# A four-layer graph network on eight cores: adjacency loaded transposed, a fused mask and maximum, an earlier gate product and new engine orders

## The diff under test

The adjacency is also handed over transposed and loaded by one DMA, the last of the queue, straight into `adj_self`; the transposes on TensorE go, and the addition of (1 + eps) times the identity is done in place, on GpSimd for all four groups in the new orders. The second attention adds its mask and takes the negated minimum in one custom pass per graph; the leaky step moves to ScalarE, and the maximum is mended on a 128x4 tile (M1). From step 6 on the gated unit computes z\*h first and then h = z\*h - (z - 1)\*n. Warm-up products go from 12, 5, 4, 4 to 12, 5, 4, 4, 4, 4: PH:3, which stood near the end, moves to the start, PH:4 stands in the fill, and PH:5 between the third and fourth group's second attention. All four orders are new; the key rows of group 0 (KB:0) go from VectorE to GpSimd.

```diff
-WARM_UP = (12,5,4,4)
+WARM_UP = (12, 5, 4, 4, 4, 4)
 # tensor order
-        PH:0@0 PH:1@1 PH:2@0 PQ:0@2 HT:0,0@1 PB@0 PQ:1 PG:0@3 PG:1@4 KQ:0@2 PO@5 U:0@4,2 S:0@0,1 HT:0,1@3 PS@4 S:1@6,7 PW:0@2
+        PH:0@1 PB@4 PH:1@4 PH:2@4 PQ:0@6 PH:3@7 HT:0,0@2 PQ:1 PG:0@7 PG:1@4 KQ:0@2 PO@3 U:0@7,2 S:0@0,1 PS@4 HT:0,1@5 U:1@6,2
...
-        GH:20@1 GI:19@7 GI:20@2 GU:19@6 GU:20@3 XT:1@2 PH:3@7 XT:2@3 XT:3@2 XT:4@7
+        GR:18@4 T:19@1 GU:18@5 GI:18@0 AG:19@7 AG:20@1 GH:19@6 XT:1@3 GR:19@0 GR:20@4 GI:19@5 GU:19@0 GH:20@7 GU:20@2 GI:20@5
+        XT:2@3 XT:3@2 XT:4@1
 # vector order
-        LN:0,0 AL:0 AM:0 PK:1 LN:0,1 HT:0,0 PQ LN:0,2 PG:0 PG:1 KQ:0 KB:0,0 KB:0,1 S:0 S:1 PE PW:0 LN:0,3 SM:0 SM:1 PS
+        LN:0,0 PK:0 PK:1 HT:0,0 PQ LN:0,1 PG:0 PG:1 KQ:0 LN:0,2 AM:0 U:0,0 S:0 PS SM:0 HT:0,1 S:1 LK:1 U:1,1 E:0 SM:1 S:2
...
 # sync: the last load
+                sp.dma_start(adj_self[:, :, :].rearrange("p g (b j) -> p (g b) j", b=GB), adj_t.rearrange("b d n -> d b n"))\
+                    .then_inc(adj_t_loaded.sem, 16)
 # tensor
-                    elif kind == "ADJ":
...
-                        for b in range(GB):
-                            last = nc.tensor.transpose(bank_of(st)[:, cols(b)], adj_in[:, g, cols(b)], ident)
-                        last.then_inc(adjT_ready.sem, 1)
 # scalar
+                    elif kind == "L1":
+                        g = st[1]
+                        act.wait_ge(*e_masked.at(g))
+                        a.activation(e1_t[:, :], e1_t[:, :], ACT.Prelu, scale=-1.0, alpha=0.2).then_inc(e_leaky.sem, 1)
 # gpsimd
+                    elif kind == "ADJ":
+                        g = st[1]
+                        pool.wait_ge(*adj_t_loaded.at(0))
+                        pool.wait_ge(*eps_ready.at(1))
+                        p.tensor_tensor(four(adj_self[:, g, :]), four(adj_self[:, g, :]),
+                                        ident_eps[:, :].unsqueeze(1).broadcast_to([128, GB, N]), ALU.add)\
+                            .then_inc(adj_self_ready.sem("gpsimd"), 1)
 # vector, D1 and M1
-                        v.tensor_tensor(t, bank_of(st)[:, :], l1_mask[:, g, :], ALU.add).then_inc(e_masked.sem, 1)
+                        for b in range(GB):
+                            last = v.tensor_tensor_reduce(t[:, cols(b)], bank_of(st)[:, cols(b)], l1_mask[:, g, cols(b)],
+                                                          -1.0, 3e38, ALU.add, ALU.min, negmax1[:, b:b + 1])
+                        last.then_inc(e_masked.sem, 1)
+                    elif kind == "M1":
+                        g = st[1]
                         dve.wait_ge(*e_masked.at(g))
-                        v.scalar_tensor_tensor(t, t, 0.2, t, ALU.mult, ALU.max).then_inc(e_leaky.sem, 1)
-                        dve.wait_ge(*e_leaky.at(g))
-                        v.tensor_reduce(negmax1[:, :], four(t), AX.X, ALU.max, negate=True).then_inc(e_negmax.sem, 1)
+                        v.scalar_tensor_tensor(negmax1[:, :], negmax1[:, :], 0.2, negmax1[:, :], ALU.mult, ALU.min)\
+                            .then_inc(e_negmax.sem, 1)
 # DF, ZD and HW from step 6 on (VectorE's; DF and HW also on GpSimd)
+                            dve.wait_ge(*z_gate.at(s))
+                            v.tensor_tensor(diff_t[:, s % RD, part_of(s)], h, z_t[:, s % RZ, part_of(s)], ALU.mult)\
+                                .then_inc(diff.sem("vector"), 1)
...
-                            v.tensor_tensor(t, t, z_t[:, s % RZ, part_of(s)], ALU.mult).then_inc(zdiff.sem("vector"), 1)
+                            dve.wait_ge(*n_gate.at(s))
+                            v.scalar_tensor_tensor(n, z_t[:, s % RZ, part_of(s)], 1.0, n, ALU.subtract, ALU.mult)\
+                                .then_inc(zdiff.sem, 1)
...
-                            v.tensor_tensor(hs[:, g, part_of(s)], t, rn_t[:, s % RR, part_of(s)], ALU.add)\
+                            dve.wait_ge(*diff.at(s))
+                            v.tensor_tensor(hs[:, g, part_of(s)], t, rn_t[:, s % RR, part_of(s)], ALU.subtract)\
                                 .then_inc(h_new.sem("vector"), 1)
```

More of the change, by code:

```diff
@@ L127 @@
-        GU:14@3 GH:15@6 GR:15@4 GU:15@2 GI:15@3 GR:16@6 GI:16@7 T:17@3 GH:16@6 GH:17@2 AG:17@4 XT:0@3 GU:16@6 GU:17@7
-        T:18@6 GR:17@4 AG:18@5 GI:17@6 T:19@4 GH:18@0 GR:18@2 AG:19@1 GU:18@7 GI:18@6 AG:20@1 GH:19@0 GR:19@7 GR:20@6
-        GH:20@1 GI:19@7 GI:20@2 GU:19@6 GU:20@3 XT:1@2 PH:3@7 XT:2@3 XT:3@2 XT:4@7
+        PH:0@1 PB@4 PH:1@4 PH:2@4 PQ:0@6 PH:3@7 HT:0,0@2 PQ:1 PG:0@7 PG:1@4 KQ:0@2 PO@3 U:0@7,2 S:0@0,1 PS@4 HT:0,1@5 U:1@6,2
+        S:1@6,7 KQ:1@1 PW:0@7 S:2@4,5 U:2@6,3 HT:0,2@0 PT:0@5,2 U:3@1,6 S:3@3,4 PW:1@7 O:0@2 PH:4@5 S:4@3,4 PT:1@5,0 S:5@1,2
@@ new lines @@
+        KQ:2@6 PT:2@0,5 O:1@4 U:4@1,2 O:2@3 PT:3@0,4 PW:2@1 S:6@2,3 O:3@7 S:7@0,1 U:5@2,4 PT:4@5,6 U:6@7,0 S:8@5,6 PW:3@4
+        PT:5@0,3 PW:4@2 O:4@1 U:7@6,0 HT:1,0@7 HT:0,3@1 S:9@4,5 O:5@6 D1:0@0 V1:0@2 S:10@6,7 U:8@4,3 KQ:3@0 PT:6@5,7 PT:7@6,4
+        O:6@5 S:11@6,7 PT1:0@3 U:9@2,4 O1:0@0 PT:8@6,1 O:7@7 S:12@3,4 O:8@1 U:10@5,7 S:13@2,3 U:11@1,6 PT:9@4,0 U:12@5,2 O:9@4
+        PT:10@0,7 Z:0@1 PT:11@6,0 O:10@3 O:11@0 S:14@6,7 H:0@4,2 HT:1,1@1 U:13@3,0 PT:12@7,6 D1:1@1 PT:13@4,2 Y:0@7 S:15@4,5
@@ new lines @@
+        U:14@1,6 V1:1@2 O:12@0 HT:1,2@7 PT1:1@3 O:13@4 HT3:0@5 O1:1@2 AG:0@7 U:15@5,1 D1:2@3 GH:0@7 GR:0@2 PT:14@1,3 GI:0@4
+        V1:2@6 GU:0@7 PT1:2@1 O:14@2 O1:2@4 PT:15@5,0 Z:1@2 O:15@7 T:1@2 H:1@0,7 GH:1@5 AG:1@4 Y:1@3 GR:1@1 HT:1,3@6 GI:1@0
+        Z:2@5 D1:3@7 V1:3@0 GU:1@3 H:2@5,2 HT3:1@1 PT1:3@6 AG:2@4 PH:5@7 O1:3@0 Y:2@5 T:3@1 GH:2@6 GR:2@7 AG:3@2 GH:3@5 GI:2@7
+        GU:2@1 Z:3@7 HT3:2@6 GU:3@3 H:3@2,4 GR:3@5 Y:3@7 T:4@4 GH:4@5 GI:3@3 AG:4@4 AG:5@0 GH:5@2 GR:4@6 GR:5@1 HT3:3@5 GU:4@4
@@ new lines @@
+        GI:4@6 AG:6@5 GI:5@1 T:7@4 GU:5@3 AG:7@4 GR:6@5 GU:6@0 GH:6@7 GI:6@6 GR:7@4 GH:7@1 GI:7@5 T:8@0 GU:7@3 AG:8@4 GH:8@5
+        T:9@7 GR:8@0 GI:8@2 AG:9@6 GU:8@4 T:10@0 GR:9@5 GH:9@3 GU:9@2 GI:9@4 AG:10@3 GH:10@5 T:11@6 GU:10@1 GR:10@7 AG:11@0
+        GI:10@4 T:12@6 GH:11@3 T:13@2 GR:11@4 GI:11@6 GU:11@1 AG:12@0 GH:12@7 AG:13@3 GR:12@6 GU:12@4 GI:12@1 GR:13@7 T:14@0
+        GH:13@2 GU:13@6 AG:14@3 GI:13@7 GH:14@6 T:15@1 GR:14@5 T:16@4 AG:15@1 GU:14@3 GI:14@0 AG:16@5 GI:15@4 GR:15@0 GH:15@7
@@ L130 @@
+        GU:15@6 GR:16@3 T:17@7 GH:16@5 GI:16@1 GU:16@0 AG:17@2 GH:17@4 T:18@5 XT:0@6 GR:17@0 GU:17@2 AG:18@1 GI:17@5 GH:18@3
+        GR:18@4 T:19@1 GU:18@5 GI:18@0 AG:19@7 AG:20@1 GH:19@6 XT:1@3 GR:19@0 GR:20@4 GI:19@5 GU:19@0 GH:20@7 GU:20@2 GI:20@5
+        XT:2@3 XT:3@2 XT:4@1
     """,
     "scalar": """
-        PX PF PK:0 LA:0,0 PQ HT:0,0 PG:0 PG:1 PB KQ:0 PL:0 LA:0,1 PO U:0,0 U:0,1 PL:1 HT:0,1 LA:0,2 LK:0 PW:0 PW:1
-        U:1,0 U:1,1 PS PW:2 U:2,0 E:0 E:1 KQ:1 HT:0,2 E:2 PW:3 LK:3 KQ:2 E:3 U:3,0 PT:2,0 PT:2,1 E:4 LK:5 PW:4 E:5
@@ L134 @@
[L134 to L143, removed]
@@ L144 @@
-        XT:1 XT:2 XT:3 XT:4
+        PX PB LA:0,0 HT:0,0 PF PQ PG:0 PG:1 KQ:0 LA:0,1 PO PL:0 PL:1 U:0,1 PL:2 PS HT:0,1 U:1,0 LK:0 E:0 PW:0 LA:0,2 KQ:1 E:1
+        LK:2 HT:0,2 E:2 LK:3 PT:1,0 E:3 PT:2,1 PW:1 LK:5 KQ:2 E:4 PT:3,0 PW:2 E:5 X1:0 LK:6 U:5,1 PT:4,0 LA:0,3 E:6 PW:3 LK:8
+        PW:4 LK:7 HT:1,0 E:7 HT:0,3 E:8 L1:0 KQ:3 E1:0 LK:9 V1:0 LK:10 PT1:0 E:9 PT:8,0 E:10 LK:11 X1:1 E:11 PT:9,1 LA:2,0
+        U:11,1 LK:12 LK:13 Z:0 E:12 E:13 HT:1,1 X1:2 PT:12,0 H:0 U:13,1 U:13,0 U:12,0 PT:13,0 PT:12,1 L1:1 PT:13,1 E1:1 E:14
@@ new lines @@
+        V1:1 N:0 PT1:1 HT:1,2 U:14,1 HT3:0 LK:15 AG:0 E:15 L1:2 GH:0 U:15,0 GR:0 E1:2 V1:2 GN:0 GU:0 PT1:2 LA:2,1 PT:15,0 HI:0
+        PT:15,1 Z:1 X1:3 T:1 H:1 AG:1 LA:2,2 GH:1 HT:1,3 GR:1 GN:1 Z:2 L1:3 N:1 E1:3 GU:1 V1:3 PT1:3 H:2 HT3:1 I:1 AG:2 T:3
+        GH:2 GR:2 LA:2,3 AG:3 GN:2 Z:3 GU:2 N:2 GH:3 H:3 HI:2 GR:3 HT3:2 GU:3 I:2 T:4 AG:4 AG:5 GN:3 GH:4 GR:4 GH:5 N:3 GR:5
+        HT3:3 HI:3 GU:4 I:3 AG:6 GN:4 T:7 GN:5 AG:7 GU:5 GR:6 GU:6 HI:5 GN:6 GR:7 HI:4 T:8 GN:7 AG:8 GU:7 T:9 GR:8 AG:9 GU:8
@@ new lines @@
+        GN:8 GR:9 T:10 GU:9 AG:10 GN:9 T:11 GR:10 GU:10 AG:11 T:12 GN:10 GR:11 T:13 GU:11 AG:12 GN:11 AG:13 GR:12 GU:12 GN:12
+        T:14 GR:13 GU:13 AG:14 HI:10 T:15 GN:13 GR:14 AG:15 T:16 GU:14 GN:14 GR:15 AG:16 HI:14 GU:15 GN:15 GR:16 T:17 HI:15
+        GU:16 AG:17 GN:16 T:18 GR:17 AG:18 GU:17 GN:17 GR:18 T:19 GU:18 AG:19 AG:20 GN:18 GR:19 GR:20 GU:19 GN:19 GU:20 GN:20
+        XT:0 XT:1 XT:2 XT:3 XT:4
+    """,
+    "vector": """
+        LN:0,0 PK:0 PK:1 HT:0,0 PQ LN:0,1 PG:0 PG:1 KQ:0 LN:0,2 AM:0 U:0,0 S:0 PS SM:0 HT:0,1 S:1 LK:1 U:1,1 E:0 SM:1 S:2
+        U:2,0 KQ:1 U:2,1 PT:0,1 PW:0 SM:2 PT:0,0 E:1 S:3 HT:0,2 SM:3 O:0 LN:0,3 U:3,0 E:2 PT:1,1 U:3,1 S:4 S:5 PT:2,0 SM:4 E:3
+        LK:4 U:4,0 U:4,1 PW:1 SM:5 O:1 PE KQ:2 O:2 PT:3,1 E:4 PW:2 S:6 O:3 S:7 SM:6 E:5 X1:0 PT:4,1 U:5,0 U:6,1 LN:1,0 S:8
+        PT:5,0 SM:7 U:6,0 E:6 O:4 PW:3 U:7,0 U:7,1 PT:5,1 PW:4 HT:1,0 S:9 SM:8 O:5 E:7 D1:0 HT:0,3 S:10 M1:0 U:8,0 SM:9 E:8
+        PT:6,0 PT:6,1 U:8,1 PT:7,0 SM:10 KQ:3 PT:7,1 S:11 O:6 E1:0 U:9,1 O1:0 PT:8,1 E:9 SM:11 LN:2,0 O:7 U:9,0 S:12 O:8
```

(49 more changed lines are left out.)

46 lines of the change are left out of this document (25 added, 21 removed).

## What the kernel has to compute

```python
# layer 0: 8-head attention, rank-one logits
feat = (h @ fc_w + fc_b) per head;  logits = (feat @ q_w + q_b) + (feat @ k_w + k_b).T
masked = leaky_relu(logits + (1 - adj) * -1e9, 0.01)
out = sigmoid(softmax(masked) @ feat @ fp_w + fp_b + h)
# layer 1: one-head attention
h = x @ W;  e = leaky_relu(h @ a1 + (h @ a2).T, 0.2)
out = softmax(where(adj > 0, e, -9e15)) @ h
# layer 2: message passing and a small network
out = relu(((1 + eps) * x + adj @ x) @ W1 + b1) @ W2 + b2
# layer 3: five rounds of a gated unit
for l in range(5):
    agg = (adj != 0).T @ (h @ weight[l])
    r, z = sigmoid(gi_r + gh_r), sigmoid(gi_z + gh_z);  n = tanh(gi_n + r * gh_n)
    h = (1 - z) * n + z * h
```

## Where the time went without the edit

| | |
|---|---|
| measured, three runs | 246.6 us median (245.42 to 248.21) |
| profiled execution, span of its slowest core | 245.6 us (the cores: 242.2 to 245.6) |
| TensorE matmul (PE) busy | 233.1 us, 95% |
| VectorE (DVE) busy | 216.5 us, 88% |
| ScalarE (ACT) busy | 202.5 us, 82% |
| GpSimd (POOL) busy | 129.3 us, 53% |
| chain that ended last: PE, DVE, ACT | 74%, 11%, 4% |
| read from memory | 4.42 MB |
| granted TensorE clock, core 0 | 0.992 of full |

### Profiler output for the unedited kernel

How to read it: one execution, slowest core, us unless ns; L and a number is a source line. 1 busy time by engine, 2 the same in 40 slices (tenths; PEclk the granted TensorE clock), 3 DMA queues, 4 the chain that set the end, 5 groups by cost and what they waited for, 6 DMA issues and landing times.

```text
span 245.6 us, 5690 instructions; the slowest of 8 cores (242.2 to 245.6 us)
## 1 busy us (share of the span) xinstructions
PE 233.1 (95%) x1689; PEld 158.4 (64%) x1689; DVE 216.5 (88%) x734; ACT 202.5 (82%) x546; POOL 129.3 (53%) x149
## 2 busy tenths in 40 slices
...
GB/s 147 213 212 151 3 0 3 1 1 4 0 4 0 0 5 0 0 3 1 4 0 3 0 1 3 0 3 1 0 3 1 3 0 0 3 0 1 3 43 129
DMA packets 9951, 5.82 MB, mean 24 GB/s; under 512 B 321, under 2 KB 9793, under 8 KB 9922
## 3 DMA queue, kind: packets, MB, share of 16 engines
q1 hardware_dynamic: 7794, 4.42, 7.0%
...
HBM read 4.42 MB, written 1.05 MB: 22 GB/s over the span
## 4 chain that ended last, share of the span: by engine, by line
PE 74%; DVE 11%; ACT 4%; SPq 3%; DMA 3%; issue 3%; DVEq 1%; POOL 0%; ACTq 0%
PE banks L512 14%; PE banks L514 14%; PE banks L513 14%; PE banks L657 12%; PE banks L646 5%; PE banks L765 3%; DMA xw<-in_x 3%; PE banks L752 3%; DVE logit L1329 2%; PE banks L625 2%; SPq L479 2%; PE banks L699 2%; PE banks L710 1%; DVE xw L1513 1%; DVE k_rows L1292 1%
## 5 line engine op out<-in xcount | busy, mean ns | idle before, releaser
L920 ACT ACTIVATE prob<-prob,negmax 128x128 f32<-128x128 f32 x128 | 49.5, 399 | 0.1
L1135 POOL TENSOR_TENSOR prob<-prob,rowinv 128x512 f32<-128x512 f32 x30 | 34.0, 1152 | 10.2 <-DVE rowinv L1353 10.0
L657 PE MATMUL banks<-u_t,probT 128*128 128x128 f32 x256 | 31.3, 277 | 0.0
L657 PEld LDWEIGHTS banks<-u_t,probT 128*128 128x128 f32 x256 | 30.1, 192 | 1.2 <-DVE probT L1359 0.2
L1329 DVE CUSTOM_DVE_ANT_0 logit<-banks,l_mask_t 128x128 f32<-128x128 f32 x128 | 28.0, 285 | 0.6 <-PE banks L625 0.6
L1183 POOL TENSOR_TENSOR hs_lo<-hs,hs_hi 128x512 f16<-128x512 f32 x10 | 12.5, 1253 | 29.9 <-DVE hs_hi L1507 12.0
L920 ACT ACTIVATION_READ_ACCUMULATOR prob<-prob,negmax 128x1 f32 x128 | 25.4, 198 | 0.0
L512 PE MATMUL banks<-agg_hi_t,wih_hi 128*128 128x512 f16 (+1 forms) x63 | 23.2, 369 | 0.4 <-DVE agg_lo_t L1446 0.4
L512 PE MATMUL banks<-hs_hi,whh_hi 128*128 128x512 f16 (+1 forms) x63 | 23.2, 369 | 0.1
L514 PE MATMUL banks<-agg_hi_t,wih_lo 128*128 128x512 f16 (+1 forms) x63 | 23.2, 369 | 0.0
L514 PE MATMUL banks<-hs_hi,whh_lo 128*128 128x512 f16 (+1 forms) x63 | 23.2, 369 | 0.0
...
## 6 DMA issues: line engine op xcount, KB each, us to landing
...
```

What stands on the lines that cost most here:

```text
L657: last = mm(bank_of(st)[:, 0:D], probT[:, b % RPT, cols(h)], u_t[:, b % RU, cols(h)], start=(h == 0), stop=(h == HEADS - 1))
L920: a.activation(prob[:, b % RP, cols(h)], prob[:, b % RP, cols(h)], ACT.Exp, scale=sign, bias=negmax[:, b % RP, h:h + 1], accum_out=rowsum[ ...
L1135: p.tensor_tensor(four(prob[:, b % RP, c]), four(prob[:, b % RP, c]), rowinv[:, b % RP, 4 * half:4 * half + 4].unsqueeze(2) .broadcast_to( ...
```

## Measured

Slower: a run takes 1.4% more time than it did.

The kernel became slower: 250.4 us median (250.04 to 250.48) against 246.6 us, a ratio of 1.0135 (95% interval 1.0092 to 1.0178). The forecast was 242.5 us.

A forecast was written before the change was run, and what follows sets the result against it. TensorE was taken to bound the kernel from about 40 us to the gates' end. Terms -1.85 + 0.85 - 2.5 - 1.0 - 0.4 = -4.9 us gave 241.7; 0.8 returned for new waits made 242.5 us, 8 in 10 within 239.5 to 246.0.

The forecast's parts named there:

- TensorE is full from 40 us, so the 1.85 us of transposes count in full: TensorE, 40 us to the gates' end: removing 16 adjacency transposes saves about 1.85 us, counted in full.
- The batch of zeros in the middle costs 0.85 us: Warm-up batch set mid-kernel on TensorE: four products at 0.21 us add about 0.85 us if no gap is there.
- The fill gives back 2.5 us, since VectorE has less behind it: Fill before 40 us: key rows and one adjacency pass leave VectorE; 2 us back from 30 to 40 us, 0.5 before.
- The second attention gives 1 us: Second attention: VectorE loses about 1 us a group; behind busy TensorE perhaps 1 us in all, between 120 and 160 us.
- The end gives 0.4 us, with z times h made early: Last chain: one pass of the 0.48 us for two leaves it, saving 0.4 us with its hand-over.
- The strongest way to the other side: Four rearranged in-order queues make TensorE wait for ScalarE and GpSimd, some 6 us over four groups, giving 248 us.

## Looking back

### Why the prediction was wrong

The cause of the measured outcome: the new order put VectorE's pass for the first group's attention mask behind the start of a run of GpSimd passes, and it took 2.48 us in place of 0.42. It stands ahead of the first logits in VectorE's queue, so everything behind it came late, and TensorE waited 2.3 us for the next transposed split. With that one step moved back into VectorE's idle time ahead of the first split, and nothing else changed, the kernel took 247.5 us in place of 250.4, which is the time of the kernel before within its interval (ratio 0.9981 to 1.0034). With VectorE's order kept and GpSimd's passes moved away, the mask pass took 0.40 us and the kernel 248.9 us. So it was neither the place nor the loads that land then, but GpSimd at work.

The held pass itself is 2.1 of these 2.9 us. The rest goes with the granted clock: behind TensorE's wait five of the eight cores were granted 0.72 of full clock from 24 to 30 us, and four of them 0.91 from 40 to 60 us, and from the first logits to the end these four took 226.0 to 226.1 us where the three at full clock took 223.8 to 224.1. With the mask made early no core was below 1.00 from 24 to 30 us, and three fell to 0.91 to 0.94 from 40 to 60 us. As all eight cores had the wait and only five the lower clock, that the wait brings it about is not shown.

The other 5 us of the miss, from the forecast of 242.5 to the 247.5 us with the mask early, are gains that did not come. At full clock, from the first logits to the end, the changed kernel takes 223.7 to 224.2 us with the mask early, and the kernel before took 222.3 to 222.7: the changed kernel is 1 to 2 us slower there, and an earlier first logit (median 19.7 us against 21.0) makes up for it. That the time then equals that of the kernel before is two effects that cancel.

The hold fits what the Trainium skill says on the page "SBUF — State Buffer", section "Who interferes with whom": a VectorE instruction in a two-port mode contends with GpSimd for a shared pair of ports, the one that issues first has the pair for its whole instruction, and the other blocks fully; a VectorE instruction with two SBUF inputs contends with a GpSimd instruction that reads SBUF. The trace agrees with the exclusion (2.48 against 0.40 us with GpSimd's passes moved) and with the role of issue order: in the kernel before with the mask late, VectorE started 0.05 us first on one core, took 0.41 us, and GpSimd's pass grew from 1.27 to 1.49; on three cores GpSimd started 0.04 us first, and the mask took 1.51 us. There the mask waited for one GpSimd pass. In the changed kernel it waited through two that followed each other without a gap; what decides between the two is not shown.

Point by point:

- *TensorE is full from 40 us, so the 1.85 us of transposes count in full.* This step failed. From 40 to 60 us VectorE (19.79 of 20 us) and ScalarE (19.65) were as full as TensorE (19.95), and each feeds the next. With the transposed load alone in the kernel before, the additions given to GpSimd, the time rose from 246.9 to 252.8 us and TensorE's busy time in that stretch fell to 17.35 us. With the transposed load, the additions left on VectorE, and the fused mask, it was 252.5 us. Work taken from TensorE turned into waits of TensorE. How the 5.9 us divide between held passes (one of 2.87 us in place of 0.68) and queues that no longer match was not separated; the loads are not it, as the first logits came no later than before.
- *The batch of zeros in the middle costs 0.85 us.* Without both later batches the kernel took 250.3 us, as with them, so the term was mis-sized, and is 0. Only part of this shows as waits in the same place: from 140 to 160 us TensorE was busy for 0.46 us less.
- *The fill gives back 2.5 us, since VectorE has less behind it.* This is the step that made the kernel slower: the fill gave nothing back and lost the time of the held mask. The 9.10 us busy from 30 to 40 us in place of 7.09 are of a core with a lower clock just before, set beside those of a core whose first logits came late (23.3 us); from 24 to 40 us at full clock TensorE was busy for 12.35 us in place of 12.50. The first logits came 1.3 us later in the median of the cores, and 1.3 us earlier with the mask pass made early. So of the 2.5 us some 1.3 were there to be had, and the term left out the 2.1 us for which the mask would be held. I priced key rows on GpSimd by their duration alone (2.04 us for both halves, against 2.64) and never asked what else GpSimd would be doing when VectorE came to its mask.
- *The second attention gives 1 us.* VectorE's part of it fell from 8.7 us (2.7 + 3.3 + 2.7) to 5.9 (3.6 + 1.3 + 1.0), 0.7 us a group, so the size was near. It did not reach the end: from 60 to 80 us GpSimd was busy for 19.54 us in place of 16.82, with the additions that it was given, and TensorE for 18.94 in place of 20.00. The largest wait in it, 0.7 us, is for a VectorE pass right behind a held one (below).
- *The end gives 0.4 us, with z times h made early.* From the start of the first output transposes behind the last gate product to the end of the core it was 7.1 us before (235.91 to 243.0) and 7.1 after (239.65 to 246.7). The shorter chain was not seen in the time: ahead of its last output transposes TensorE waited 1.9 us for VectorE and GpSimd, where it had waited 1.0.
- *The strongest way to the other side* was that TensorE would wait for ScalarE and GpSimd in the new queues, by 6 us. The side was right and GpSimd was in it, but in the main not as a late supplier: it held VectorE.

One of these held passes remains when the mask is early. In that run, on core 1, the small pass on the maxima took 1.02 us (VectorE's lines first) while GpSimd was at the adjacency addition which the change gave it, and TensorE's next products waited 0.69 us for the VectorE pass behind it:

```profile
64.65 1.02 DVE L1341 SCALAR_TENSOR_TENSOR negmax<-negmax 128x8 f32<-128x8 f32 x1
65.59 0.28 DVE L1383 TENSOR_TENSOR h0b<-banks,h0b 128x128 f32<-128x128 f32 x1
```

```profile
64.38 1.26 POOL L1119 TENSOR_TENSOR adj_self_t<-adj_self_t,ident_eps 128x512 f32<-128x512 f32 x1
```

```profile
66.02 0.59 PE L614 MATMUL banks<-k_rows,q_rows 128*128 128x512 f16 x2 [0.69 <-DVE h0b L1383]
```

What this costs the whole kernel was not run.
